# A joined feed-forward and attention stage with scores one slot sooner, and its convolution with the data stationary

## What was changed

- Joined stage: the scores of tiles 1 to 3 of a group (product, copy and fence) are placed at slot offset -2 instead of -1, that is one slot sooner; tile 0 stays. On GpSimd the fence of a slot is now issued ahead of the average of that slot.
- The eight products that reverse x_in, and their copies back (now in place), move from the convolution stage into the last slots of the joined stage: groups 0 to 5 in slots END+4 to END+9, group 6 in END+18, group 7 in the last slot.
- The eight Toeplitz loads go to eight buffers of their own and are issued when the last feed-forward step of the joined stage is done, instead of in the convolution stage through a ring of four.
- Convolution: for each channel the 128x32 block of x_in is stationary and the 128 columns of the Toeplitz matrix move. Four channels go to the four 32-partition strips of a PSUM bank in turn. Each step of 16 channels then is copied to SBUF, turned by four transposes, and copied out to y; the copies alternate between ScalarE and VectorE.

```diff
--- before.py
+++ after.py
@@ -1786,9 +1786,16 @@
         x_in = big_b[:, 9600:13696].rearrange("p (b d) -> p b d", b=B)
         cT_all = xnT[:]
-        x_turned = big_b[:, 0:4096]
         y = big_b[:, 4096:8192].rearrange("p (b d) -> p b d", b=B)
-        HEADS3 = 4
+        HEADS3, CH = 4, 16
+        def toeplitz_at(buffer, column, channels=CH):
+            return buffer[:, column:column + channels * P].rearrange("p (c t) -> p c t", c=channels)
+        toeplitz = [[toeplitz_at(big_b, 4096)], [toeplitz_at(big_b, 6144)], [toeplitz_at(big_b, 0)], [toeplitz_at(big_b, 2048)],
+                    [toeplitz_at(big_a, 0)], [toeplitz_at(big_a, 2048)], [toeplitz_at(big_a, 4096)],
+                    [toeplitz_at(big_b, 8192, 8), toeplitz_at(big_a, 11200, 8)]]
+        t_in = [sig(f"toeplitz{k}") for k in range(P // CH)]
         def l3_constants():
@@ -1839,7 +1846,7 @@
             fence = cut(GK).rearrange("p (j k) -> p j k", j=G)
             best = cut(HEADS3 * 32).rearrange("p (h r e) -> p r h e", h=HEADS3, r=4)
             minus_max, total, share, rstd2, spread2 = (cut(4) for _ in range(5))
-            assert off[0] <= 12288
+            assert off[0] <= 11200
             xf = [buffer[:, 0:GT].rearrange("p (j d) -> p j d", j=G) for buffer in (l1_gate, l1_up)]
             xnT3 = l1_down[:].rearrange("p a b -> p (a b)")[:, 0:GT]
             kept = att_w[0]["wq"][:, 0:HEADS3 * KEYS].rearrange("p (h k) -> p h k", h=HEADS3)
@@ -1897,11 +1904,33 @@
                 a, rest = divmod(k - o, C)
                 return [a - 1] if rest == 0 and 1 <= a <= NG else []
-            def tiles_at(k, o):
-                return [G * a + j for j in range(G) for a in [(k - o - 12 - 6 * j) // C - 1]
+            x_flipped, x_rev_ok = sig("x_in_flipped"), sig("x_reversed")
+            def flips_at(k):
+                slots = {END + LAG + 1 + g: [g] for g in range(NG - 2)} | {END + 18: [NG - 2], TAIL - 1: [NG - 1]}
+                return slots.get(k, [])
+            def tiles_at(k, o, only=range(G)):
+                return [G * a + j for j in only for a in [(k - o - 12 - 6 * j) // C - 1]
                         if (k - o - 12 - 6 * j) % C == 0 and 0 <= a < NG]
+            def scores_at(k):
+                return tiles_at(k, -1, [0]) + tiles_at(k, -2, range(1, G))
             with nc.Block() as block:
+                @block.sync
+                def _(sp):
+                    sp.wait_ge(*kernel_stored(16))
+                    sp.wait_ge(*d_made(END))
+                    sp.wait_ge(*hd_ok(vector_count(END)))
+                    sp.wait_ge(*hp_ok(END - vector_count(END)))
+                    sp.wait_ge(*fx_ok(NG * S))
+                    for k, buffers in enumerate(toeplitz):
+                        rows = CH // len(buffers)
+                        for i, buffer in enumerate(buffers):
+                            src = bass.AP(kernel_dram.tensor, (k * CH + i * rows) * 2 * P, [[1, P], [2 * P, rows], [1, P]])
+                            sp.dma_start(buffer, src).then_inc(t_in[k].sem, 16)
                 @block.tensor
                 def _(pe):
                     def down(k):
@@ -1963,6 +1992,15 @@
                         pe.wait_ge(*c_ok(n + 1))
                         pe.matmul(b_bank[:, 0:256], cT_all[:, n * P:(n + 1) * P], film[:, 0:256], start=True, stop=False)
                         pe.matmul(b_bank[:, 0:256], ones[0:1, :], film_b[:, 0:256], start=False, stop=True).then_inc(f_made.sem, 1)
+                    def flip_group(g):
+                        if g == 0:
+                            pe.wait_ge(*tanh_ok(END))
+                            pe.wait_ge(*prod_ok(END))
+                        pe.wait_ge(*f_ok(G * g + G))
+                        after(pe, x_rev_ok, g - 1)
+                        pe.matmul(gate_bank[g % 2][:, :], flip[:], x_in[:, G * g:G * g + G, :].rearrange("p b d -> p (b d)"),
+                                  start=True, stop=True).then_inc(x_flipped.sem, 1)
                     for k in range(TAIL):
                         g, c = divmod(k, C)
@@ -1985,7 +2023,7 @@
                             keys(a)
                         for a in groups_at(k, 10):
                             queries(a)
-                        for n in tiles_at(k, -1):
+                        for n in scores_at(k):
                             scores(n)
                         for n in tiles_at(k, 7):
                             turn_probs(n)
@@ -1995,6 +2033,8 @@
                             film_products(n)
                         if LAG <= k < END + LAG:
                             down(k - LAG)
+                        for g in flips_at(k):
+                            flip_group(g)
                 @block.scalar
                 def _(act):
@@ -2059,6 +2099,10 @@
                     def mixed(n):
                         act.wait_ge(*c_made(n + 1))
                         act.copy(cT_all[:, n * P:(n + 1) * P], b_bank[:, 0:P]).then_inc(c_ok.sem, 1)
+                    def reversed_group(g):
+                        act.wait_ge(*x_flipped(g + 1))
+                        act.copy(x_in[:, G * g:G * g + G, :].rearrange("p b d -> p (b d)"), gate_bank[g % 2][:, :]).then_inc(x_rev_ok.sem, 1)
                     act.wait_ge(*head_ok(1))
                     for k in range(TAIL):
@@ -2085,12 +2129,14 @@
                             keys(a)
                         for a in groups_at(k, 10):
                             queries(a)
-                        for n in tiles_at(k, -1):
+                        for n in scores_at(k):
                             scores(n)
                         for n in tiles_at(k, 7):
                             turned_probs(n)
                         for n in tiles_at(k, 8):
                             mixed(n)
+                        for g in flips_at(k):
+                            reversed_group(g)
                 @block.vector
                 def _(dve):
@@ -2232,12 +2278,12 @@
                             make_hidden(k)
                         if due(k) is not None:
                             add_sums(due(k))
+                        for n in scores_at(k):
+                            add_fence(n)
                         for n in tiles_at(k, 5):
                             average(n)
                         for a in groups_at(k, 5):
                             powers(a)
-                        for n in tiles_at(k, -1):
-                            add_fence(n)
                         for step in range(4):
                             for a in groups_at(k, 12 + step):
                                 film_input(a, step)
@@ -2256,74 +2302,66 @@
             for s in (spread_ok, rstd_ok, mean_steps):
                 s.close(2 * B if s is mean_steps else 2 * NG)
             xf_steps.close(3 * NG)
+            x_flipped.close(NG)
+            x_rev_ok.close(NG)
             head_ok.close(1)
-        CH = 16
         def convolution():
-            n_steps, RING = P // CH, 4
-            toeplitz = [big_a[:, i * CH * P:(i + 1) * CH * P].rearrange("p (c t) -> p c t", c=CH) for i in range(RING)]
-            t_in = [sig(f"toeplitz{u}") for u in range(RING)]
-            conv_made, y_ok = sig("convolved"), sig("y_copied")
-            x_flipped, x_rev_ok = sig("x_in_flipped"), sig("x_reversed")
-            x_rev = x_turned.rearrange("p (b d) -> p b d", b=B)
+            z = [big_a[:, 6656 + u * GT:6656 + (u + 1) * GT] for u in range(4)]
+            conv_made, z_turned = sig("convolved"), sig("z_turned")
+            z_ok = [sig("z_even_ready"), sig("z_odd_ready")]
+            y_ok = [sig("y_even_copied"), sig("y_odd_copied")]
+            STEPS3 = P // CH
+            def copies(eng, parity, copy):
+                for k in range(STEPS3 + 2):
+                    if k < STEPS3 and k % 2 == parity:
+                        eng.wait_ge(*conv_made(k + 1))
+                        if k >= 4:
+                            eng.wait_ge(*z_turned(k - 3))
+                        copy(z[k % 4], banks[k][:, :]).then_inc(z_ok[parity].sem, 1)
+                    last = k - 2
+                    if last >= 0 and last % 2 != parity:
+                        eng.wait_ge(*z_turned(last + 1))
+                        copy(y[:, :, last * CH:(last + 1) * CH].rearrange("p b c -> p c b"),
+                             banks[last][:, :].rearrange("p (c b) -> p c b", c=CH)).then_inc(y_ok[parity].sem, 1)
             with nc.Block() as block:
-                @block.sync
-                def _(sp):
-                    sp.wait_ge(*kernel_stored(16))
-                    with sp.Fori(0, n_steps // RING) as i:
-                        for u in range(RING):
-                            sp.wait_ge(*conv_made(RING * i))
-                            src = bass.AP(kernel_dram.tensor, (RING * i + u) * (CH * 2 * P), [[1, P], [2 * P, CH], [1, P]])
-                            sp.dma_start(toeplitz[u], src).then_inc(t_in[u].sem, 16)
+                @block.tensor
+                def _(pe):
```

(51 more changed lines are left out.)

## The computation

```python
# layer 3 attention: 4 heads of 32 over 120 keys, only the best 32 scores of a row are kept
scores = einsum('bthd,bghd->bhtg', Q, K) / sqrt(32)
scores = where(vision_mask, scores, -inf)
topv, topi = top_k(scores, 32); probs = softmax(topv)
c_t = einsum('btg,bgd->btd', scatter(probs, topi).mean(heads), x_vision @ Wv) * text_mask
x = layernorm(x_text); scale_in, shift_in = split(c_t @ W_film_in + b_film_in)
x = x * (1 + mod_gate * scale_in) + mod_gate * shift_in
# s4d: one causal filter K[d, :] of 128 taps for each channel d
y[b, t, d] = sum over s <= t of K[d, t - s] * x[b, s, d] + x[b, t, d] * D_skip[d]
```

## Where the time went without the edit

| | before |
|---|---|
| median of 3 runs | 2734.0 us (2732.07 to 2739.4) |
| the profiled execution | 2732.76 us |
| its span | 2731.0 us |
| granted TensorE clock, mean | 0.91 |
| busy: PE, PEld | 88%, 56% of the span |
| busy: DVE, ACT, POOL | 58%, 42%, 42% of the span |
| Toeplitz loads | 8 of 1024 KB, 9.8 us to landing (median) |

### Its profile

One profiled execution on the slowest core, in us unless ns is written; L12 is line 12 of the kernel. 1 busy time (PEld: TensorE's weight loads), 2 busy tenths in 40 slices (PEclk: granted clock), 3 DMA queues, 4 the chain that ended last, 5 costly groups with the idle time before them and its releaser, 6 DMA issues. The chain is left out here.

```text
span 2731.0 us, 43195 instructions
## 1 busy us (share of the span) xinstructions
PE 2394.9 (88%) x13859; PEld 1538.6 (56%) x13859; DVE 1572.6 (58%) x4110; ACT 1155.2 (42%) x2341; POOL 1157.5 (42%) x1920
## 2 busy tenths in 40 slices
PE   5998899999999978877989959999999999468965
PEld 3776566666666646663457746655655555155324
DVE  4775333333333358864257754588778888623665
ACT  4665222222222257752256635655655565211111
POOL 2554688830000068852445432555555555300231
PEclk9999899999999979998999989999999999556775
DMA  7000000000000030002200000000000000030001
GB/s 195 1 2 1 1 1 0 0 2 0 0 0 0 0 99 2 2 2 63 62 1 2 1 1 1 1 1 1 1 1 1 1 1 1 1 99 24 0 0 31
DMA packets 52021, 41.16 MB, mean 15 GB/s; under 512 B 11744, under 2 KB 42218, under 8 KB 51850
## 3 DMA queue, kind: packets, MB, share of 16 engines
q1 hardware_dynamic: 49698, 37.85, 5.1%
q10 hardware_dynamic: 2112, 1.13, 0.2%
q0 software_dynamic: 48, 0.13, 0.0%
HBM read 36.74 MB, written 2.36 MB: 14 GB/s over the span
## 5 line engine op out<-in xcount | busy, mean ns | idle before, releaser
L1513 DVE TENSOR_TENSOR big_b<-big_b,psum 128x512 f32<-128x512 f32 x256 | 176.1, 688 | 427.3 <-PE psum L1468 377.8
L1488 ACT ACTIVATE big_b<-psum 128x512 f32<-128x512 f32 x256 | 152.8, 597 | 513.6 <-PE psum L1466 513.6
L1457 PEld LDWEIGHTS psum<-big_a,big_b 128*128 128x128 f32 x2048 | 268.6, 192 | 121.5 <-issue 121.5
L1466 PE MATMUL psum<-xnT,big_a 128*128 (+1 forms) x512 | 263.5, 596 | 10.5 <-PEq L171 10.5
L1457 PE MATMUL psum<-big_a,big_b 128*128 128x128 f32 x2048 | 269.5, 275 | 0.0
L1468 PE MATMUL psum<-xnT,big_a 128*128 (+1 forms) x512 | 262.3, 594 | 0.0
L2185 POOL TENSOR_TENSOR big_a<-big_a 128x512 f32<-128x512 f32 x100 | 128.3, 1283 | 312.5 <-DVE big_a L2165 238.2
L1915 PEld LDWEIGHTS psum<-big_b,big_a 128*128 128x128 f32 x1600 | 208.5, 196 | 66.6 <-issue 62.3
L1915 PE MATMUL psum<-big_b,big_a 128*128 128x128 f32 x1600 | 218.8, 281 | 0.0
L1974 PE MATMUL psum<-xnT,big_b 128*128 128x512 f32 x400 | 210.3, 608 | 5.2 <-PEq L1796 3.1
L884 POOL TENSOR_TENSOR big_b<-big_b 128x960 f32<-128x960 f32 x64 | 114.5, 1789 | 220.1 <-DVE big_b L821 220.0
(11 more groups left out here) (387 smaller groups left out, 5043.5 us busy)
## 6 DMA issues: line engine op xcount, KB each, us to landing
big_b<-expert_weights SPq DMA_DIRECT2D x64, 128.0 KB, 3.1
big_a<-kernel_pad SPq DMA_DIRECT2D x8, 1024.0 KB, 9.8
x<-in_x_dram SPq DMA_DIRECT2D x4, 512.0 KB, 9.5
big_a<-in_L_ffn_w_gate_dram SPq DMA_DIRECT2D x1, 2048.0 KB, 9.0
big_a<-in_L_ffn_w_up_dram SPq DMA_DIRECT2D x1, 2048.0 KB, 14.0
out_dram<-x SPq DMA_DIRECT2D x8, 256.0 KB, 2.3
big_a<-in_L_ffn_down_w_dram SPq DMA_DIRECT2D x1, 1536.0 KB, 8.2
big_b<-in_ctx_dram SPq DMA_DIRECT2D x2, 720.0 KB, 12.1
```

Of the source, the lines that this page charges most:

```text
L1457: ins = pe.matmul(sum_bank[order.index(e) % SUMS][:, j * P:(j + 1) * P], hidden[c % HIDDEN][r, j * P:(j + 1) * P], parts[c][2][r, :], star ...
L1466: pe.matmul(gate_bank[c % 2][:, :], gate, tokens, start=True, stop=True).then_inc(g_made.sem, 1)
L1488: act.activation(acted[c % 2], gate_bank[c % 2][:, :], ACT.Silu).then_inc(silu_ok.sem, 1)
L1513: dve.tensor_tensor(hidden[c % HIDDEN], acted[c % 2], up_bank[c % 2][:, :], ALU.mult).then_inc(h_ok.sem, 1)
```

## A guess before measuring

It took TensorE in the joined stage, VectorE in its last slots and TensorE in the convolution as bounds; 11.6 - 3 + 5 + 10 + 29 = 52.6 us off 2734 us gave 2682 us, range 2660 to 2706 us.

## On the chip

Faster: a run takes 3.1% less time than it did.

The kernel takes 2651.2 us (median of 4 runs, 2643.22 to 2654.35) against 2734.9 us before: a ratio of 0.9694, 95% interval 0.968 to 0.9709, or 84 us less. The profiled executions have spans of 2649.7 and 2731.0 us.

What follows compares the result with a forecast made beforehand.

Steps and rivals of the forecast that it cites:

- Convolution, predicted 29 us: Convolution stage: 58 us, bound by weight loads at the half clock, falls to 29 us with transposes and last copies.
- Full slots, predicted 5 us: Full slots of the joined stage: the earlier fence spares TensorE some 5 us.
- Last slots, predicted 8.6 us: VectorE, last group: three fence waits of 3.86 us go, 11.6 us; reversals ahead of tile 0 add about 3 us.
- Reversals, predicted 10 us: Reversal stage of 13.5 us ahead of the convolution: one of eight stays exposed, about 3.5 us, so 10 us go.
- The loads: Toeplitz loads for the convolution: 9.8 us each, done behind the last slots of the joined stage.
- The rest: From the first product of the feed-forward of layer 3 on: predicted change 0 us.
- The strongest way to the other side: Convolution and full slots: no strip overlap, half clock, 67 us of products, some 20 us of stalls; 2753 us; slower 0.03.

## Looking back

### Why the prediction was wrong: the direction and the places held, two sizes did not

The main cause of the 84 us is the new form of the convolution's products, with 32 instead of 128 loaded columns and in four strips: with the old form put back alone the kernel took 2685.3 us, 34 us more than the 2651.2 us. Next to it stands the fence that VectorE no longer waits for: with the scores and the fence put back alone the kernel took 2680.3 us, 29 us more. The other 21 us or so are what is left, and no run takes them apart; in the profile the exposed reversals with their change of stage are 11.0 us shorter, and the loads and the clock at the start of the convolution give 2.9 us.

**Convolution, predicted 29 us, measured 42.7 us: the mis-sized term, 14 us of the miss.** The prediction took 0.26 us a product from the busy time of products with 128 loaded and 128 moving columns (from start to start they take 0.89 us for four, 0.22 each), let the strips overlap "as far as half", kept both clocks open with 17 to 34 us of products, and so left 29 us for what took 18.6 us. The overlap held; what failed is the price of a product. All 128 products took about 11 us, and even at the half clock, with which the new form began, a product took 0.10 us (20 in 2.01 us), 13 us for 128, less than the lower of the two bounds. With the Toeplitz matrices loaded ahead as in the changed kernel, but the old form of the product, the stage took 58.4 us and the kernel 2685.3 us, 34 us more than the changed one; with the new form and the products of one strip one behind the other the stage took 28.5 us; with the strips in turn 18.6 us. So the change of sides is worth 29.9 us of the stage and the strips 9.9 us. The loads ahead are worth 2.9 us, though TensorE had waited 6.4 us for one before: the old stage had begun at the full clock, and its first half of the products took 3.9 us less than in that run. The product went from 0.43 us to 0.16 us and then to 0.08 us.

The clock is a part of that, and not the larger one. The old form ran at 0.50 for all of its 55 us, with TensorE busy in every microsecond. Before the change it had begun at 1.00, with 0.22 us a product, and then fallen to 0.50. With the new form the clock rises within the first three steps and is 1.00 from there on. At the half clock a product took 0.43 us in the old form, 0.24 us in the new form in one strip, and 0.10 us with the strips in turn; at the full clock 0.22, 0.16 and 0.08 us. An estimate from these rows: at the half clock throughout, the changed stage would have taken 13 us of products, 7 us of transposes (eight times 0.91 us) and the gap of 3.6 us at the end, 24 us instead of 18.6 us. So the rise gives some 5 us of the 39.8 us between the old form and the new, and the form with its strips the rest; for the old form the full clock would have been worth far more, 27 us (128 times 0.43 less 0.22 us). Why the clock rises is not settled: with 32 products of 512 moving columns put between those of the old form, which leave no gap either, it stayed at 0.50 for 109 us, and the kernel took 2738.8 us.

The Trainium skill (TensorE: Matmul & The Clock Gate, Part 3: Packing small matmuls — row/col tiling) has products with 32 stationary columns run at the same time when their outputs lie in different 32-partition strips, and gives a speedup of 2.38 times for three tiles with 512 moving columns. This trace agrees that they overlap, with a smaller factor: 2.57 to 1.26 us a step, 2.0 times for four strips with 128 moving columns.

**Full slots, predicted 5 us, measured 21 us: the other mis-sized term.** The prediction named the place, VectorE's wait for the fence, but put the worth for TensorE at "some 5 us" without a working. TensorE was busy 515.37 of 550 us there, so 34.6 us were to be had, and 22.8 us were left after. VectorE's waits for the fence were 18.4 us in those 550 us, twelve of them, and none was left after. A wait of VectorE passes to TensorE as VectorE makes its operands and its new tokens, and the half clock that follows a gap is paid on top: four products took 1.91 instead of 1.05 us behind a gap of 4.41 us. Over the 550 us the mean clock rose from 0.96 to 0.98, by an estimate 11 us, next to 12 us less of idle time. With the scores and the fence put back alone the kernel took 2680.3 us and the full slots 658.2 us instead of 635.5 us. With the fence ahead of the average but the scores in their old slot it took 2657.6 us. So the order on GpSimd alone gives 23 us of the 29 us, as VectorE had waited for a fence that stood behind an average of 2 us, and the slot adds 6 us to it. In the last slots that is ScalarE's copy of the scores, which comes out from behind the share (waits of 2.08 us with the order alone); what the slot gives in the full ones, 4.2 us, is left open. By the schedule the slot alone would give all 29 us, since one slot sooner fence and average no longer meet; that was not run.

**Last slots, predicted 8.6 us, measured 11.6 us.** The 11.6 us for three waits of 3.86 us ahead of the last tiles are seen (11.0 us). The 3 us to be paid for the reversals in front of tile 0 were too much: they stood where TensorE waited anyway, and with all reversals behind the last tile the last slots were only 0.9 us shorter.

**Reversals, predicted 10 us, measured 11 us of the stretch, and yet their spreading is of no account.** The prediction had one of the eight reversals exposed and seven hidden in the slots before. The step reads the path rightly and misses what follows it. With all eight behind the last tile they took 9.83 us in a row, and the kernel took 2649.2 us, the same as the 2651.2 us with seven of them spread. 1.5 us of the exposed time came back as a convolution that starts at the full clock, 0.9 us in the last slots, and in the profile 7.3 us in a rest with the same code. Part of why before had paid more for them is that their stage, 14.1 us with its change of stage, had let TensorE wait for ScalarE's copies in each pair, 0.87 us; in the changed code the next product needs only the copy of two groups before.

**The loads** were done in time, as predicted: no product of the convolution waits for one. The prediction read the old stage's 58 us as products "bound by weight loads at the half clock", 0.43 us each, which are 55 us; it overlooked the wait of 6.4 us for a load and the full clock at the start, which nearly cancel. After the change the loads ran at 290 GB/s next to the last group, whose groups of four MAX8 took 0.84 us with and without them.

**The rest** took 3.5 us more in the profile. The clock there alternates between half and full in a pattern that differs from profile to profile (241.8 to 249.1 us for the same code in seven kernels), so nothing of the change has to be behind it, and nothing shows that it isn't. The strongest way to the other side that the prediction named, strips that don't overlap at the half clock and 20 us of stalls from the earlier scores, had neither: the strips overlap, the clock rises, and no gap of TensorE in front of the scores is seen in the full slots.

### What to carry to other kernels

For many small products (here 128 of 128x128 by 128x32) try the narrow operand as the stationary one, with the outputs in the four 32-partition strips in turn; here 0.43 us a product became 0.08 us, and the four transposes and one more copy a step cost far less than that. Size the gain of a removed wait on a helper engine by the idle time and the half-clock products that stand behind it on the busiest engine, not by how full that engine looks. Before moving exposed work off the path, ask what it does for the clock of what follows: taking 7 us of it away gave nothing that could be measured, and 1.5 us of that is a convolution that then starts at the half clock.

### What the runs showed of the hardware that was not expected

- TensorE at a busy share of 100% can stay at the half clock: products with 128 loaded and 32 moving columns stood at 0.50 for 55 us, and at 0.50 for 109 us with a product of 512 moving columns behind every fourth. With 32 loaded and 128 moving columns the stage went to 1.00 within its first three steps.
- Loading 32 instead of 128 columns counts even in one strip: with 128 moving columns 0.16 us a product at the full clock, against 0.22 us with 128 loaded columns in the joined stage, and 0.24 us at the half clock, against 0.43 us with 128 loaded and 32 moving. With four strips in turn it was 0.08 and 0.10 us.
- 9.83 us of unbroken products ahead of a stage bring its first 48 products from 4.64 to 3.15 us.
